# Attention scores from two exact float32r halves of q and k, two heads in the two halves of the partitions

**Trace summary.** One profiled execution on the slowest core, in us unless ns is written; L12 is line 12 of the kernel. 1 busy time (PEld: TensorE's weight loads), 2 busy tenths in 40 slices (PEclk: granted clock), 3 DMA queues, 4 the chain that ended last, 5 costly groups with the idle time before them and its releaser, 6 DMA issues.

```text
span 2312.2 us, 28449 instructions
## 1 busy us (share of the span) xinstructions
PE 1978.8 (86%) x9176; PEld 779.3 (34%) x9176; DVE 1752.0 (76%) x2088; ACT 1110.2 (48%) x1521; POOL 413.7 (18%) x159
## 2 busy tenths in 40 slices
PE   3676888898988988988898888989898998988997
PEld 1333322253224432244232542225322442243233
DVE  6575987888876778867878788777887778778761
ACT  2343446543653445635455345544465454633552
POOL 0002700064001610035100550006400130012000
PEclk8788879997998979989799888999899997988887
DMA  3115302141022300232020420213102210231000
GB/s 117 37 46 98 112 1 37 31 107 47 1 37 66 100 21 1 37 92 84 10 37 5 107 74 1 37 43 96 46 2 37 47 46 10 37 55 46 1 1 9
DMA packets 37756, 105.29 MB, mean 46 GB/s; under 512 B 5904, under 2 KB 6288, under 8 KB 37456
## 3 DMA queue, kind: packets, MB, share of 16 engines
q1 hardware_dynamic: 37584, 103.12, 18.4%
HBM read 73.35 MB, written 4.19 MB: 34 GB/s over the span
## 4 chain that ended last, share of the span: by engine, by line
issue 54%; PE 19%; POOL 11%; DVE 7%; DMA 6%; ACT 2%; POOLq 0%; DVEq 0%; SPq 0%; ACTq 0%
POOL NM L522 7%; PE pv L1301 6%; DMA AN<-in_adjT 6%; PE st L1293 4%; POOL M L515 3%; DVE MX L1005 3%; PE ms L1229 2%; PE st L1264 1%; DVE PM L1030 1%; DVE LP L879 1%; DVE LP L888 1%; PE ms L1165 1%; POOL PT L489 1%; PE ms L1209 1%; PE ms L1116 1%
## 5 line engine op out<-in xcount | busy, mean ns | idle before, releaser
L1030 DVE TENSOR_TENSOR PM<-PT,M 128x1024 f32<-128x1024 f32 x512 | 602.9, 1221 | 209.3 <-ACT PT L746 208.1
L1005 DVE TENSOR_REDUCE MX<-st 128x1 f32<-128x1024 f32 x512 | 609.0, 1219 | 159.8 <-PE st L1264 157.9
L746 ACT ACTIVATE PT<-st 128x1024 f32<-128x1024 f32 x512 | 496.2, 1020 | 292.1 <-PE st L1293 292.1
L1264 PE MATMUL st<-KS,QS 96*128 96x512 bf16 x1024 | 359.7, 455 | 127.7 <-DVE MX L1005 51.6
L489 POOL TENSOR_TENSOR PT<-PT,POW 128x8 f32<-128x8 f32 x32 | 59.0, 1844 | 1683.4 <-DVE PT L803 1683.4
L1293 PE MATMUL st<-QS,KS 99*128 99x512 bf16 x1024 | 298.2, 415 | 27.8 <-issue 20.0
L1301 PE MATMUL pv<-PM,VV 128*32 128x512 f32 x2048 | 276.0, 612 | 45.7 <-DVE PM L1030 45.7
L1229 PE MATMUL ms<-LP,WHS 128*128 128x512 f32 x512 | 251.9, 618 | 60.4 <-DVE WHS L898 59.1
L1301 PE MATMUL pv<-PT,VV 128*32 128x512 f32 x2048 | 278.5, 616 | 0.0
L654 ACT ACTIVATE LP<-LP,LMIN 128x1024 f32<-128x1024 f32 x128 | 147.0, 1149 | 181.9 <-DVE LMIN L888 181.9
L1264 PEld LDWEIGHTS st<-KS,QS 96*128 96x128 bf16 x1024 | 93.2, 108 | 374.0 <-DVE MX L1005 190.3
(11 more groups left out here) (146 smaller groups left out, 1806.9 us busy)
## 6 DMA issues: line engine op xcount, KB each, us to landing
AN<-in_adjT SPq DMA_DIRECT2D x64, 512.0 KB, 3.5
AM<-in_adjT SPq DMA_DIRECT2D x64, 512.0 KB, 3.4
QS<-QP SPq DMA_DIRECT2D x96, 128.0 KB, 5.3
KS<-QP SPq DMA_DIRECT2D x96, 128.0 KB, 5.5
XT<-in_xT SPq DMA_DIRECT2D x8, 512.0 KB, 3.6
out_T<-PM SPq DMA_DIRECT2D x8, 512.0 KB, 2.6
MAT<-in_mats SPq DMA_DIRECT2D x1, 1280.0 KB, 5.5
QS<-CR SPq DMA_DIRECT2D x48, 8.0 KB
```

The source lines that it names most:

```text
L746: nc.scalar.activation(PT[:, n % 3, 2 * pr:2 * pr + 2, :], st[pr][:, :, :], ACT.Exp).then_inc(sems["p_ready"], 1)
L1005: nc.vector.reduce_max(MX[:, g, t, h:h + 1], st[tick % 2][:, :, :].rearrange("p a n -> p (a n)"), AX.X).then_inc(sems["mx_read"], 1)
L1030: nc.vector.tensor_tensor(PM[:, n % 2, 2 * pr:2 * pr + 2, :], PT[:, n % 3, 2 * pr:2 * pr + 2, :], M1[:, t:t + 1, hs(it)].to_broadcast([P, ...
L1264: ins = nc.tensor.matmul(st[tick % 2][:, half, :], QS[0:KROWS, h, t * P:(t + 1) * P], KS[0:KROWS, h, hs(half)], start=True, stop=True)
```

**Timings so far.**

| | before |
|---|---|
| time, median of 3 runs | 2312.44 us (2307.32 to 2313.13) |
| span of the profiled execution | 2312.2 us |
| mean granted TensorE clock | 0.887 |
| PE busy | 1978.8 us (86%) |
| DVE busy | 1752.0 us (76%) |
| ACT busy | 1110.2 us (48%) |
| POOL busy | 413.7 us (18%) |
| DMA, share of 16 engines in all | 18.8% |

**Reference program.**

```python
q = (src @ Wq + bq).reshape(Bb, Nn, h, dh).transpose(0, 2, 1, 3)
k = (src @ Wk + bk).reshape(Bb, Nn, h, dh).transpose(0, 2, 1, 3)
scores = jnp.einsum('bhid,bhjd->bhij', q, k) / np.sqrt(dh)
attn = jax.nn.softmax(scores, axis=-1)
for r in range(Wv.shape[0]):          # 4 relations
    v_r = (src @ Wv[r] + bv[r]).reshape(Bb, Nn, h, dh).transpose(0, 2, 1, 3)
    mask = (adj_matrix == r)[:, None]
    out = out + jnp.einsum('bhij,bhjd->bhid', attn * mask, v_r)
```

**Patch.** q and k are split into two float32 numbers instead of three bf16 ones: the high half keeps the upper bits (an AND with -4096), the low half is what is left. Three pairs (high·high, high·low, low·high) make 48 rows for a head. Two heads then lie in partitions 0 to 63 and 64 to 127, and their score matmuls, in float32r, use one half of the array's rows each and write different banks. A tick takes two heads and half of the keys instead of one head and all keys; its maximum gives two numbers per row, negated, and a minimum joins the halves. The split moves from ScalarE (four copies) and VectorE (two subtractions) to VectorE alone (two ANDs and two subtractions). The stacking takes 24 DMAs per graph as before, of as many bytes each. The branch for other adjacency values (not taken with these inputs, nothing of it is in the rows) copies its operands first.

```diff
-        QS = sb("QS", [P, NH, N], BF16)
-        KS = sb("KS", [P, NH, N], BF16)
+        QS = sb("QS", [P, NH // 2, N], F32R)
+        KS = sb("KS", [P, NH // 2, N], F32R)
...
-QK_PIECES = [(0, 0), (0, 1), (1, 0), (1, 1), (0, 2), (2, 0)]
-KROWS = 16 * len(QK_PIECES)
+QK_PIECES = [(0, 0), (0, 1), (1, 0)]
+HIGH = -4096
+HROWS = P // 2
+KROWS = DH * len(QK_PIECES)
...
# ScalarE, in pre
-                    nc.scalar.copy(QP[:, w, 0, :], QK[:, w, :]).then_inc(sems["p1_ready"], 1)
...
-                    nc.scalar.copy(QP[:, w, 1, :], QK[:, w, :]).then_inc(sems["p2_ready"], 1)
...
# VectorE, in pre
-                            nc.vector.tensor_tensor(QK[:, w, :], QK[:, w, :], QP[:, w, 0, :], ALU.subtract).then_inc(
-                                sems["r1_ready"], 1)
...
-                            nc.vector.tensor_tensor(QP[:, w, 2, :], QK[:, w, :], QP[:, w, 1, :], ALU.subtract).then_inc(
-                                sems["p3_ready"], 1)
...
+                    nc.vector.tensor_scalar(QP[:, w, 0, :].bitcast(I32), QK[:, w, :].bitcast(I32), HIGH, None,
+                                            ALU.bitwise_and).then_inc(sems["hi_ready"], 1)
...
+                    nc.vector.tensor_tensor(QP[:, w, 1, :], QK[:, w, :], QP[:, w, 0, :], ALU.subtract).then_inc(
+                        sems["lo_ready"], 1)
...
# VectorE, each tick
-                    nc.vector.reduce_max(MX[:, g, t, h:h + 1], st[tick % 2][:, :, :].rearrange("p a n -> p (a n)"),
-                                         AX.X).then_inc(sems["mx_read"], 1)
+                    nc.vector.tensor_reduce(MX[:, g, t, part, :, s], st[tick % 2][:, :, :], AX.X, ALU.max,
+                                            negate=True).then_inc(sems["mx_read"], 1)
...
# TensorE, each tick
-                for half in range(2):
-                    ins = nc.tensor.matmul(st[tick % 2][:, half, :], QS[0:KROWS, h, t * P:(t + 1) * P],
-                                           KS[0:KROWS, h, hs(half)], start=True, stop=True)
+                for x in range(2):
+                    rows = slice(HROWS * x, HROWS * x + KROWS)
+                    ins = nc.tensor.matmul(st[tick % 2][:, x, :], QS[rows, s, t * P:(t + 1) * P],
+                                           KS[rows, s, hs(part)], start=True, stop=True)
...
# TensorE, each step, for pr in range(2)
-                        h = 4 * g + 2 * pr + x
-                        ins = nc.tensor.matmul(st[pr][:, x, :], KS[0:SROWS, h, t * P:(t + 1) * P],
-                                               QS[0:SROWS, h, hs(it)], start=True, stop=True)
+                        rows = slice(HROWS * x, HROWS * x + SROWS)
+                        ins = nc.tensor.matmul(st[pr][:, x, :], KS[rows, 2 * g + pr, t * P:(t + 1) * P],
+                                               QS[rows, 2 * g + pr, hs(it)], start=True, stop=True)
```

More of the change, by code:

```diff
@@ L20 @@
 F32 = mybir.dt.float32
+F32R = mybir.dt.float32r
 BF16 = mybir.dt.bfloat16
@@ L133, in build @@
         M1 = sb("M1", [P, NT, N], U8)
-        MX = sb("MX", [P, 2, NT, 4])
+        MX = sb("MX", [P, 2, NT, NHALF, 2, 2])
         MNEG = sb("MNEG", [P, 2, NT, 4])
         MR = sb("MR", [P, 2, NT, 4])
-        CM = sb("CM", [P, 2, NT, CROWS, 4], BF16)
-        CR = sb("CR", [CROWS * 4, N], BF16)
+        CM = sb("CM", [P, 2, NT, 2, CROWS, 2], BF16)
+        CR = sb("CR", [CROWS * 4, N])
         PT = sb("PT", [P, 3, 4, HALF])
@@ L146, in build @@
         XB = PT[:, 2, 1, 0:P]
+        KG = PT[:, 2, 1, P:3 * P].rearrange("p (s n) -> p s n", s=2)
+        QG = PT[:, 2, 2:4, :]
         AR = PT[:, 2, 0, :].bitcast(I32)
@@ L170, in build @@
         X2 = sb("X2", [P, N])
-        QP = sb("QP", [P, 2, 3, N], BF16)
+        QP = sb("QP", [P, 2, 2, N])
         RCP = sb("RCP", [P, 16, 4])
@@ L216, in build @@
             ("pre_rs", 2), ("post_rs", 2), ("pre_ln", 4), ("post_ln", 4), ("rx_ready", 4),
-            ("p1_ready", 2), ("r1_ready", 2), ("p2_ready", 2), ("p3_ready", 2),
-            ("stack_in0", 16 * 2 * len(QK_PIECES)), ("stack_in1", 16 * 2 * len(QK_PIECES)),
+            ("hi_ready", 2), ("lo_ready", 2),
+            ("stack_in0", 16 * 4 * len(QK_PIECES)), ("stack_in1", 16 * 4 * len(QK_PIECES)),
             ("mx_full", 8 * NT), ("mx_read", 8 * NT),
             ("mneg_ready", 2), ("c1_ready", 2), ("mr_ready", 2), ("c2_ready", 2), ("cm_ready", 2),
-            ("ct_full", 2), ("ct_read", 2), ("c_in", 2 * 16 * CROWS),
+            ("ct_full", 2), ("ct_read", 2), ("c_in", 2 * 16 * 2),
             ("st_full", 64), ("p_ready", 64), ("pm_ready", 64), ("p_used", 32), ("u_ready", 4),
             ("out_done", 16), ("flag_ready", 1), ("u_done", 2),
-            ("r_adj", 16 * STEPS), ("r_xb", STEPS), ("r_v", STEPS), ("r_vc", STEPS), ("r_st", STEPS), ("r_p", STEPS),
+            ("r_adj", 16 * STEPS), ("r_xb", STEPS), ("r_qk", STEPS), ("r_v", STEPS), ("r_vc", STEPS), ("r_st", STEPS), ("r_p", STEPS),
             ("r_below", STEPS), ("r_mask", STEPS), ("r_pm", 3 * STEPS), ("r_acc", 3 * STEPS), ("r_done", STEPS),
@@ L324, in build @@
         block = ctx.enter_context(nc.Block())
-        VAL, HEAD, LN, FF, GAT, QKV, SPLIT = NT // 2 + 1, 11, 9, 20, 9 + NT, 4, 8
+        VAL, HEAD, LN, FF, GAT, QKV, SPLIT = NT // 2 + 1, 11, 9, 20, 9 + NT, 4, 5
         def idle(steps):
@@ L393, in stack @@
             def stack(b, g):
-                for piece, ready in ((0, "p1_ready"), (1, "p2_ready"), (2, "p3_ready")):
+                for piece, ready in ((0, "hi_ready"), (1, "lo_ready")):
                     for w, dst in enumerate((QS, KS)):
@@ L399, in stack @@
                             if pair[w] == piece:
-                                sp.dma_start(dst[slot * DH:(slot + 1) * DH, 4 * g:4 * g + 4, :],
-                                             QP[64 * g:64 * g + 64, w, piece, :]).then_inc(sems[f"stack_in{g}"], 16)
+                                for x in range(2):
+                                    row = HROWS * x + slot * DH
+                                    sp.dma_start(dst[row:row + DH, 2 * g:2 * g + 2, :].bitcast(F32),
+                                                 QP[64 * g + 32 * x:64 * g + 32 * x + 32, w, piece, :]).then_inc(
+                                        sems[f"stack_in{g}"], 16)
             def negated_maxima(b, g):
                 sp.wait_ge(*at("ct_read", b, g + 1))
-                for c in range(CROWS):
-                    sp.dma_start(QS[KROWS + c:KROWS + c + 1, 4 * g:4 * g + 4, :],
-                                 CR[4 * c:4 * c + 4, :]).then_inc(sems["c_in"], 16)
+                for x in range(2):
+                    row = HROWS * x + KROWS
+                    sp.dma_start(QS[row:row + CROWS, 2 * g:2 * g + 2, :].bitcast(F32),
+                                 CR[2 * CROWS * x:2 * CROWS * (x + 1), :]).then_inc(sems["c_in"], 16)
             def val(b, has_post, has_pre):
@@ L452, in _ @@
                     load_an((0, g), t)
+            sp.wait_ge(dmade, 15)
             stack((0, 0), 0)
@@ L679, in pre @@
                         yield
-                for w in range(2):
-                    for half in range(2):
[L683 to L687, removed]
-                    nc.scalar.copy(QP[:, w, 0, :], QK[:, w, :]).then_inc(sems["p1_ready"], 1)
[L689 to L692, removed]
-                    nc.scalar.copy(QP[:, w, 1, :], QK[:, w, :]).then_inc(sems["p2_ready"], 1)
-                    yield
-                yield from idle(2)
+                yield from idle(SPLIT)
             def maxima_out(b, g):
@@ L701, in maxima_out @@
                 if g == 1:
-                    act.wait_ge(*at("c_in", b, 16 * CROWS))
+                    act.wait_ge(*at("c_in", b, 16 * 2))
                 elif not is_first(b):
@@ L719, in general_step @@
                 nc.scalar.copy(XB, RES[:, :].rearrange("p (t n) -> p t n", t=NT)[:, t, :]).then_inc(sems["r_xb"], 1)
+                keys = KS[:, 2 * g:2 * g + 2, :].bitcast(F32).rearrange("p s (t n) -> p s t n", t=NT)
+                queries = QS[:, 2 * g:2 * g + 2, :].bitcast(F32).rearrange("p s (i n) -> p s i n", i=NHALF)
+                for x in range(2):
+                    rows = slice(HROWS * x, HROWS * x + SROWS)
+                    nc.scalar.copy(KG[rows, :, :], keys[rows, :, t, :])
+                    ins = nc.scalar.copy(QG[rows, :, :], queries[rows, :, it, :])
+                ins.then_inc(sems["r_qk"], 1)
                 act.wait_ge(*at_step("r_st", step, 1))
@@ L735, in main @@
                 if has_pre:
-                    act.wait_ge(*at("p3_ready", graph_of(b, 1), 2))
+                    act.wait_ge(*at("lo_ready", graph_of(b, 1), 2))
                 side = gat_of((gat, pre, val, post), b, has_gat)
@@ L762, in main @@
                         with act.Else():
-                            for name in ("r_adj", "r_xb", "r_p"):
+                            for name in ("r_adj", "r_xb", "r_qk", "r_p"):
                                 act.sem_inc(sems[name], per[name] // 2)
@@ L781, in _ @@
```

(60 more changed lines are left out.)

**Effect.** The edit cost 1.6% of the run time.

The changed kernel takes 2348.51 us (median of 4 runs, 2340.68 to 2352.63) where the kernel before takes 2312.18 us: a ratio of 1.0156, 95% interval 1.0129 to 1.0182. It is slower by 1.6%.

What follows compares the result with a forecast made beforehand. TensorE's order was taken to bound steps light on VectorE, VectorE those with graph attention's masks, both near full in ticks. Steps -36, ticks -56, ANDs up to +16: -75 us, about 2240 us, between 2160 and 2325.

Steps and rivals of the forecast that it cites:

- The two heads of a pair run side by side: Score matmuls in steps and ticks: a pair's two heads run at the same time in the two halves of the rows.
- two passes: Score matmuls: float32r takes two passes like float32, a pair still costs 0.44 us, total 2335 us; any slower result: 0.15.
- A pair costs 0.22 us instead of 0.44: Score matmuls, if float32r streams as fast as bf16: TensorE saves 0.44 us a step, 0.22 a tick.
- The ticks' term, -56 us: Ticks: half of 64 times 0.22 us counted, 7 us a graph, 56 us saved in eight graphs.
- A thinner stream could lose clock: TensorE: a thinner stream could lower its clock, already 0.50 in one stretch; holds up the range's upper end, no size given.
- The steps' term, -36 us: Steps: 4 us saved a graph with graph attention, 6 us in each of the last two, 36 us together.
- Where VectorE is the bound: Steps where graph attention's masks fall, VectorE busy 24.7 of 25 us: nothing gained there.
- The steps of the six graphs with graph attention: Steps: some six a graph give the full 0.44 us, ten about 0.15, 4 us saved a graph.
- The last two: Steps of the last two graphs, without graph attention: about 0.2 us saved in each of 32 steps, 6 us a graph.
- VectorE's two ANDs, 16 us: The split on VectorE: two added ANDs at an estimated 1 us each cost up to 16 us.

**Why the prediction was wrong.**

The forecast was 2240 us, 75 us faster; measured were 2348.5 us, 36 slower. **The main cause: the ticks' half-row matmuls.** With the ticks' score matmuls alone put back on all rows of the array the kernel took 2297.9 us, 51 us less. Each tick has one pair of half-row matmuls alone between dense matmuls over all rows. There every move between the two kinds costs TensorE about 0.2 us, half of it a weight load that nothing covers, and the granted clock of the ticks fell from 0.85 to 0.77.

- *"The two heads of a pair run side by side": right.* Two half-row matmuls start together and take 0.50 us in the timeline, as long as either of them. Float32r also went through the array once, not twice as float32 does; the way that the prediction gave to a slower end, two passes, did not occur.
- *"A pair costs 0.22 us instead of 0.44": the step that failed.* It priced only the streaming of the columns and put the ways in and out at nothing. In a tick at the full clock the pair holds 0.43 us, the matmul behind it 0.11 us more than before, and the one ahead of the pair 0.10 us more. That is 0.64 us where two serial bf16 matmuls held 0.44, and the tick went from 2.15 to 2.35 us. With the matmuls over all rows a like tick took 2.18 us.
- *The ticks' term, -56 us, had the wrong sign:* the ticks went from 894.5 to 956.4 us. Full-row ticks took 904.4 us, so about 52 of the 62 us come with the half rows. Most of that goes with the clock, which the forecast had left out of its sum: over all ticks it was 0.77 with the pairs, 0.85 before and 0.89 with full rows. The ticks can be compared one by one, from the start of one maximum to the start of the next, 504 places in all. In the 242 places where the changed kernel and the one with full-row ticks both ran at the full clock (for nine tenths of the place or more), the pairs cost 14 us. In the 89 where both ran at 1.2 GHz, they won 11. In the 155 where the changed kernel alone was at the lower level, or longer there, they cost 51; the other 18 come to -3. Against the kernel before, the same three sums are 28, -12 and 47 us. Even with one full-row matmul in place of the pair, which is the price that the forecast gave it, the ticks took 862.9 us, so -56 would have been too much.
- *A thinner stream could lose clock: half right.* The clock did fall in the ticks, and it had no price in the sum. With one full-row matmul of 512 columns in each tick, as short a stream as a pair's, it was 0.84 over all ticks, against 0.89 with two and 0.77 with the pairs: the shorter stream explains a part. Whether the waits at the moves or the smaller number of rows at work did the rest stays open. In the steps of the last two graphs, where products stand on both sides of the scores, TensorE spent 30 us at 1.2 GHz before and 30 after although the scores went to half rows, which speaks against the rows and does not prove it.
- *The steps' term, -36 us, was -23.* Where VectorE is the bound little was gained, as forecast. In the steps with graph-attention matmuls the period went from 4.54 to 4.44 us, not by 0.44: the four score matmuls hold 0.66 us instead of 0.88 and the matmul behind them gives 0.1 back. The steps of the six graphs with graph attention won 7 us, not 24. The last two, whose steps went from 2.82 to 2.52 us (from one exponential to the same one of the next step), won 16, not 12.
- *VectorE's two ANDs, 16 us: too dear, and small.* One takes 0.68 us, so sixteen take 11; with the split as changed and all score matmuls on full rows the ticks stood within 6 us of before.

Why do pairs win in the steps and lose in the ticks? In a step two pairs follow each other, so four matmuls share one way in and one way out, and the way in was paid before as well. The products ahead of the scores use 32 columns of the array each, and behind them the weights of the four bf16 matmuls too began to load only at 634.59, the start of those matmuls:

```profile
634.59 0.55 PEld L1293 LDWEIGHTS st<-QS,KS 99*128 99x128 bf16 x4 [0.84 <-issue]
```

In the last two graphs products stand on both sides. In a tick one pair pays for both ways, and both are new. Where two pairs happened to follow each other in a tick, they held 0.66 us and the matmuls on either side some 0.2 more, about the 0.87 us that four bf16 matmuls held there (812.77 to 813.64). That the moves themselves lower the clock is not shown.

The Trainium skill, "TensorE: Matmul & The Clock Gate", Part 3, gives a pack of tiles the time of one matmul and some 4 ns for each further tile. The trace agrees for the pair by itself (0.50 us for both and for either), and shows a cost that this formula has no term for, the moves in and out. The same part says that weight loads overlap with running matmuls only where they go to other rows. It also says that a load to the background weight buffer is pulled ahead. Here full-row loads ran under full-row matmuls (a load began at 810.20, 0.42 us ahead of its use, under a dense matmul), and loads across a move did not. This goes against the first of the two sentences as it stands, and the measurement decides; which buffer a load used, no row shows.

**What to carry to other kernels.**

Price a small packed matmul by the distance from the matmul before it to the one after it, not by its columns: here a half-row pair streamed for half the time of two serial matmuls and, with its neighbours, held TensorE for longer (0.64 us for 0.44), since it stood alone between full-row matmuls. Pack where the array changes its tiling anyway, and leave single pairs between full-row matmuls on full rows; two pairs in a row about broke even there. Read the granted clock of the stage as well, for most of the loss went with it. When the same edit acts in two stages, run each stage's part alone. Here the half rows were worth -39 us in the steps and +52 us in the ticks, against float32r on full rows, and the better kernel, 2297.9 us, was half of the change.

**What the hardware showed that was not expected.**

- Float32r streamed 512 columns over all rows at bf16's rate but for some eight per cent: at the full clock one matmul began 0.23 us after the other, in bf16 0.22. Four in a row behind the products held 1.04 us where bf16 held 0.88, the larger part of the difference being the wait at the first. With all else as changed and no half rows, the kernel took 2336.1 us where the one before took 2310.4 beside it.
- Weight loads of 128 columns take 0.18 to 0.19 us in float32 and float32r at the full clock, and 0.10 us in bf16. The Trainium skill, "TensorE: Matmul & The Clock Gate", section "Weight-path perf modes", says that the fast weight load is off for float32; the two times fit that, but no row shows which way a load was made.
- The granted clock of the ticks was 0.77 with half-row pairs and 0.89 with the same matmuls over all rows, the dense work in them being the same; the kernel before had 0.85. In the steps it was 0.91 with pairs and 0.97 with full rows, and there the pairs were faster all the same.
- At 1.2 GHz in both kernels, ticks with pairs were no slower than those with full rows: 89 of them took 11 us less.
